# Sixteen of the 64 transposes of a batch's exponentials moved from TensorE to SyncE's DMA queue

## The edit

The four (part, expert) blocks of both token groups of quarter 0, 16 blocks of 128x128 float16 (32 KB) for each batch, are transposed by 16 DMA transfers from `expl_parts` to `expl_t`, issued by SyncE once the first quarter's exponentials are there and the mix of the previous batch is done. TensorE's groups 0 and 1 and their two copies go away; the other six groups stay, with the counts of their semaphores adapted. `mix(b, 0)` waits for the 16 transfers, and so does the first writing of the next batch's exponentials.

```diff
+            for b in range(B):
+                if b:
+                    sp.wait_ge(s["mix"], 2 * b)
+                sp.wait_ge(s["exp_lo"], NQ * b + 1)
+                for e in range(4):
+                    for part in range(2):
+                        for j in range(2):
+                            sp.dma_start(expl_t[:, part, e, j * P:(j + 1) * P], expl_parts[:, part, j, e * P:(e + 1) * P], transpose=True).then_inc(s["etd"], 16)
             for i in range(NT):
                 sp.wait_ge(x["acc"], NA * (i + 1))
...
                 pe.wait_ge(s["exp_lo"], NQ * b + q + 1)
-                if g >= 2:
-                    pe.wait_ge(s["et_act" if j else "et_dve"], NQ * b + q)
+                if g >= 4:
+                    pe.wait_ge(s["et_act" if j else "et_dve"], (NQ - 1) * b + q - 1)
                 elif b:
                     pe.wait_ge(s["so_dve"], NQ * b)
...
                 if q == 0:
-                    pe.wait_ge(s["et_dve"], NQ * (b + 1))
-                    pe.wait_ge(s["et_act"], NQ * (b + 1))
+                    pe.wait_ge(s["et_dve"], (NQ - 1) * (b + 1))
+                    pe.wait_ge(s["et_act"], (NQ - 1) * (b + 1))
...
             def mix(b, q):
                 pe.wait_ge(s["so_dve"], NQ * b + q + 1)
                 if q == 0:
+                    pe.wait_ge(s["etd"], 16 * 16 * (b + 1))
                     pe.wait_ge(s["div"], NQ * (b + 1))
...
                 ahead(0)
-                transposes(b, 0)
-                transposes(b, 1)
                 conditioned(block_keys)
...
                 if b:
                     act.wait_ge(s["den"], NQ * b)
-                    act.wait_ge(s["et"], 2 * NQ * b)
+                    act.wait_ge(s["et"], 2 * (NQ - 1) * b)
+                    act.wait_ge(s["etd"], 16 * 16 * b)
...
                 in_(b, 0)
-                copy_t(b, 1)
                 copy_t(b, 3)
...
                 ahead(0)
-                copy_t(b, 0)
                 ahead(1)
                 copy_t(b, 2)
```

More of the change, by code:

```diff
@@ L1419, in phase_moe_experts @@
              ("load load_w load_b2 half ones beta seed seed_hi seed_in t stat var sd rstd shifted ident norm_d norm_a sq sqr l2 unit_t unit_hi unit_lo "
-              "log drained top max topc gt gr all below weight exp exp_hi exp_lo tok_hi tokw rowr rows et et_dve et_act "
+              "log drained top max topc gt gr all below weight exp exp_hi exp_lo tok_hi tokw rowr rows et etd et_dve et_act "
               "slot in_dve in_act den den_out hid div gelu out so_act so_dve mix x3 dve").split()}
@@ L1817, in copy_t @@
                     act.wait_ge(s["mix"], 2 * b)
-                act.wait_ge(s["et"], 2 * NQ * b + g + 1)
+                act.wait_ge(s["et"], 2 * (NQ - 1) * b + g - 1)
                 act.activation(expl_t[:, :, 4 * q:4 * q + 4, j * P:(j + 1) * P], bank[2 + j].bitcast(F16).rearrange("p (a e n) -> p a e n", a=2, e=4), ACT.Copy).then_inc(s["et_act"], 1)
@@ L2041, in copy_t @@
                     dve.wait_ge(s["mix"], 2 * b)
-                dve.wait_ge(s["et"], 2 * NQ * b + g + 1)
+                dve.wait_ge(s["et"], 2 * (NQ - 1) * b + g - 1)
                 dve.tensor_copy(expl_t[:, :, 4 * q:4 * q + 4, j * P:(j + 1) * P], bank[2 + j].bitcast(F16).rearrange("p (a e n) -> p a e n", a=2, e=4)).then_inc(s["et_dve"], 1)
```

## The computation

```python
logits = jnp.einsum('bnd,des->bnes', x_n, mu_n)
dispatch = jax.nn.softmax(logits, axis=1)
combine = jax.nn.softmax(logits.reshape(B, N, E * S), axis=-1)
slot_in = jnp.einsum('bnd,bnes->besd', x_ln, dispatch)
h = jax.nn.gelu(jnp.einsum('besd,edh->besh', slot_in, W1) + b1[None, :, None, :], approximate=False)
slot_out = jnp.einsum('besh,ehd->besd', h, W2) + b2[None, :, None, :]
out = jnp.einsum('bsd,bns->bnd', slot_out.reshape(B, E * S, D), combine)
```

## Where the time went without the edit

| | |
|---|---|
| time before, median of 3 | 905.87 us (905.21 to 906.52) |
| profiled execution, its own time | 905.53 us |
| its span | 903.8 us |
| TensorE busy (PE) | 830.4 us, 92% |
| VectorE / ScalarE / GpSimd busy | 553.1 / 388.6 / 179.6 us |
| share of DMA engines of SyncE's queue (q1) | 5.0% of the span |
| the 256 transposes (L1556), first and last start | 646.7 and 809.9 us |

### Its profile

How to read it: one execution, slowest core, us unless ns; L and a number is a source line. 1 busy time by engine, 2 the same in 40 slices (tenths; PEclk the granted TensorE clock), 3 DMA queues, 4 the chain that set the end, 5 groups by cost and what they waited for, 6 DMA issues and landing times. The chain is left out here.

```text
span 903.8 us, 31850 instructions
## 1 busy us (share of the span) xinstructions
PE 830.4 (92%) x13064; PEld 602.0 (67%) x13067; DVE 553.1 (61%) x2118; ACT 388.6 (43%) x1683; POOL 179.6 (20%) x365
## 2 busy tenths in 40 slices
PE   6677897899999999999999999977698999998998
PEld 4566544777787788778877887653366565766654
DVE  7999789655555554444444444456666666566487
ACT  5777566533333333333333333334535363653411
POOL 1000000022322236664222222236000000000100
PEclk9999799955555555555555555557799999999999
DMA  9400000000000000000000000012000000000000
GB/s 302 168 1 0 1 0 1 14 3 4 3 3 4 3 4 3 3 3 3 4 3 4 3 4 3 4 53 84 1 1 2 2 1 1 1 1 1 1 24 24
DMA packets 10443, 16.75 MB, mean 19 GB/s; under 512 B 2969, under 2 KB 8329, under 8 KB 9866
## 3 DMA queue, kind: packets, MB, share of 16 engines
q1 hardware_dynamic: 10152, 14.91, 5.0%
q10 hardware_dynamic: 162, 0.01, 0.0%
HBM read 13.87 MB, written 1.05 MB: 17 GB/s over the span
## 5 line engine op out<-in xcount | busy, mean ns | idle before, releaser
L1179 PEld LDWEIGHTS psum<-parts,w_hh_parts 128*128 128x128 f16 x8192 | 240.8, 104 | 91.6 <-DVE parts L1283 89.8
L1179 PE MATMUL psum<-parts,w_hh_parts 128*128 128x4 f16 (+1 forms) x8192 | 260.9, 168 | 4.4 <-DVE parts L1283 2.5
L1123 POOL TENSOR_SCALAR values<-hot,w_ih 128x256 f16<-128x256 f16 x256 | 122.2, 479 | 266.2 <-DVE parts L1287 217.3
L1221 PE MATMUL psum<-values,hot 128*128 128x256 f16 x512 | 170.2, 436 | 0.0
L1241 ACT ACTIVATE r_gate<-psum 128x8 f32<-128x8 f32 x256 | 46.1, 180 | 237.4 <-PE psum L1179 237.4
L1280 DVE TENSOR_TENSOR_SCAN n_in<-r_gate,psum 128x24 f32<-128x24 f32 x256 | 52.1, 203 | 124.9 <-ACT r_gate L1241 124.7
L1283 DVE TENSOR_TENSOR_SCAN parts<-k_gate,steps 128x24 f16<-128x24 f32 x256 | 54.6, 213 | 82.9 <-ACT steps L1248 82.9
L615 PE MATMUL psum<-w,w_ih_parts 128*128 128x64 f16 (+2 forms) x612 | 89.3, 306 | 0.7 <-PEq L627 0.7
L1221 PEld LDWEIGHTS psum<-values,hot 128*128 128x128 f16 x512 | 75.7, 181 | 0.0
L367 PE MATMUL psum<-hit,ones_bf 128*128 128x64 bf16 x1024 | 49.5, 201 | 17.8 <-DVE hit L482 17.7
L1246 ACT ACTIVATE k_gate<-psum 128x8 f32<-128x8 f32 x256 | 46.3, 181 | 37.5 <-PE psum L1179 0.2
(11 more groups left out here) (340 smaller groups left out, 1252.3 us busy)
## 6 DMA issues: line engine op xcount, KB each, us to landing
w<-in_w_dram SPq DMA_DIRECT2D x2, 1024.0 KB, 8.5
mu_unit<-in_mu_dram SPq DMA_DIRECT2D x1, 2048.0 KB, 15.7
bw<-in_bw_dram SPq DMA_DIRECT2D x2, 1024.0 KB, 18.7
moe_w<-in_moe_w_dram SPq DMA_DIRECT2D x2, 1024.0 KB, 6.2
x_tok<-in_x_dram SPq DMA_DIRECT2D x4, 256.0 KB, 3.4
x_chan<-in_x_chan_dram SPq DMA_DIRECT2D x1, 1024.0 KB, 8.8
out_dram<-junk SPq DMA_DIRECT2D x8, 128.0 KB, 1.7
w_ih<-in_w_ih_dram SPq DMA_DIRECT2D x1, 768.0 KB, 6.9
```

Of the source, the lines that this page charges most:

```text
L1123: pool.tensor_scalar(values[:, pair % RING, part, :], k.hot[:, 1, n, :], gated_parts[:, part, n, e:e + 1], 0.0, ALU.mult, ALU.add).then_in ...
L1179: return pe.matmul(out, w, state, start=False, stop=last, skip_group_check=True)
L1221: p = pe.matmul(bank[SPARSE_BANK[c]][:, 0:D], k.hot[:, 0, n, c * P:(c + 1) * P], values[:, pair % RING, part, :], start=(n == 0 and part = ...
```

## Expected

TensorE was taken to set the pace in the four expert batches. Savings of 2.7 + 1.3 + 1.4 = 5.4 us from 905.9 us, with a little back, gave 900.8 us, range 899.0 to 922.0.

## Measured

Change in run time: -0.65%.

| | before | changed |
|---|---|---|
| median | 905.87 us (5 runs, 904.01 to 906.52) | 899.65 us (5 runs, 898.18 to 900.75) |
| profiled execution, its own time | 905.53 us | 898.18 us |
| its span | 903.8 us | 896.4 us |
| TensorE busy | 830.4 us | 822.7 us |
| VectorE / ScalarE busy | 553.1 / 388.6 us | 550.2 / 384.9 us |

The ratio is 0.9935, with a 95% interval of 0.9919 to 0.9952: 6 us faster, between 4.3 and 7.3. In a second comparison on one chip, with 24 runs of the kernel before, it was 0.9937 (0.9914 to 0.9960).

The account below looks back on a forecast made before the run.

Parts of the forecast that it names:

- The transposes' queue time: TensorE's queue, batches 0, 1 and 2: removing 16 transposes saves 0.9 us in each, 2.7 us in the sum.
- The wait for the copies to free their banks: Transposes 2 and 3 no longer wait for copies of 0 and 1: 0.73 us in batch 1, 1.4 us over the batches.
- The last batch: Batch 3: the 16 transposes take 1.8 us, but a product behind them waits for VectorE's copy, so 1.3 us counted.
- little back: Unitemised allowance for time given back, set against the 5.4 us saving from 905.9 us in forecasting 900.8 us.
- The copies saved on VectorE and ScalarE: Copies spared on these two engines ran in TensorE's shadow and were claimed to be worth nothing more.
- The transfers fit into the window: SyncE's 16 transfers per batch, before the first product with expert outputs: some 36 us available; any overlap ends them well in time.
- The forecast's worst case: Transfers don't overlap, 2.8 us each, 44.8 us per batch; TensorE stands some 7 us before each mix, near 931 us; slower: 0.31.

## Afterwards

### Why the prediction was right, and where its terms were off

The main cause is that TensorE, which sets the pace of the experts' stage, no longer makes 16 of a batch's 64 transposes and no longer waits for the copies of these 16 before it makes the next group; the transfers that took their place ran behind its other work. In batches 1 and 2, at a granted clock of 1.00 in both profiles of either kernel, this cut a batch from 50.15 to 48.58 us. The kernel went from 905.87 to 899.65 us, 6.2 us less, where 5.4 us were summed up and, with 0.3 us given back, 900.8 us foretold.

- **The transposes' queue time, 0.9 us in each of batches 0 to 2.** It held in batches 1 and 2. With the 16 transposes put back but not copied out, the stretch they lie in grew from 6.95 to 7.85 us, by 0.90 us. Batch 0 begins at a reduced clock that differs between profiles (0.60 to 0.86 from 640 to 645 us), so the term was not read there. Over all runs that kernel took 901.83 us against 899.38 us for the changed one; its ratio to the kernel before was 0.9975 (0.9957 to 0.9993), so by totals the size of this term is known only roughly.
- **The wait for the copies to free their banks, 1.4 us in all.** The wait was rightly found, but undersized. It was 0.88 us for each of batches 1 and 2, so 1.8 us: the record shows 0.73 us of idle time, and the starts lie 0.15 us further apart beyond that. With the transposes made again but not copied, the stretch was 7.85 us against 8.73 us before.
- **The last batch, 1.3 us.** The reason given was right: the product of block keys waits for a copy of VectorE (0.43 us idle), which the 16 transposes had hidden. The size was wrong, by more than double: it was 0.4 to 0.6 us. The 1.8 us from which it was taken are those of 16 transposes at a reduced clock; in a second profile of the same kernel, at the full clock, they took 1.05 us. There the step from the block sums to the keys is 3.68 us, against 3.27 us after the change. Between profiles that both have a reduced stretch (0.76 and 0.74), the way from the sums to the second quarter's products went from 7.16 to 6.59 us.
- **What the sum left nearly out.** The "little back" was 0.3 us in all. In each of batches 1 and 2 it was 0.2 us. The step before the mix, where TensorE has one more wait, grew from 1.00 to 1.15 us, and it was 1.16 us in a kernel without any transfers that waits there on a semaphore fired long ago; the turn of the batch adds 0.05 us. Before the last batch's mix the same wait cost nothing (0.96 us in both kernels). The 0.2 us nearly offset the undersized bank wait, so that 1.6 us forecast and 1.57 us measured for batches 1 and 2 agree better than their terms do.
- **The copies saved on VectorE and ScalarE are worth nothing but the bank wait.** With the copies gone and the transposes back, the rest of the batch took 41.65 us, as in the changed kernel (41.63) and no less than before (41.42), and the kernel took 2.5 us more than the changed one by the medians; had the relief of these engines been the gain, it would have stayed.
- **The transfers fit into the window.** They did, with room to spare: 16 were issued in 21.89 us of a window of 36 us from the end of the previous mix. That they overlap was taken from four plain loads, and 0.31 was left for a slower kernel. With the transfers left out altogether (a kernel whose output is wrong) a batch took 48.54 us against 48.58 us, so they cost next to nothing besides. The forecast's worst case, one after another at 2.8 us each, did not occur: each lands 2.4 us after its issue, but the next is issued 1.37 us after the one before. The 931 us named for that case don't follow from its numbers: 7.1 us for each of four batches on 900.8 us give 929 us, and with the 36 us that the saving leaves, 8.8 us for each, 936 us. With 32 transfers for each batch TensorE stood 4.8 to 9.1 us before each mix, because their issue alone took 43 us, and the kernel took 929.93 us. The window is thus what makes 16 a gain and 32 a loss.

Added at equal clock, the terms are 0.9 - 0.2 in batch 0 (an estimate from batches 1 and 2), 1.57 in each of batches 1 and 2 and 0.4 to 0.6 in the last: 4.2 to 4.4 us, where 5.1 us were foretold with what was given back. The two timed comparisons gave 6.2 and 5.4 us, with intervals that reach down to 4.3 and 3.6 us. What lies between was not traced to any work of the kernel. Executions of the kernel before alone spread from 899.2 to 907.75 us, and the granted clock of the last batch, 0.91 in one of its profiles and 1.00 in another, made 4.3 us of difference in that batch. So the chance of the clock suffices for the rest, but that it is the rest was not shown. The mechanism of the forecast was right; that its total comes so near the measured one is in part luck.

### What to carry to other kernels

In this kernel, work moved from the engine that sets the pace to a DMA queue was worth the pitch at which it stood in that engine's queue, plus the waits for buffers that went with it, less up to 0.2 us for each batch where that engine now waits once more. It was worth about half where what stood behind it in the queue was not ready yet. It was free as long as the number of transfers times the pitch of their issue, plus one landing, stayed under the time from when their source is ready to when their result is read. Count that product before moving more of the same: here 16 x 1.37 us fitted into 36 us and 32 x 1.34 us did not. Compare stretches in which both profiles have the same granted clock, make them long enough that a low stretch which only moved is in both, and don't read a change of a few microseconds from one pair of spans.

### What the runs showed of the hardware

- A DMA transpose of 128x128 float16 (32 KB) within the on-chip memory, issued by SyncE, is followed by the next after 1.31 to 1.37 us (16 in 20.96 to 21.89 us, 32 in 41.78 to 42.98 us); it lands 2.4 us after its issue (median). The Trainium skill, page VectorE: DVE Perf Modes, section The three transpose paths, gives 1309 ns for a 128x128 transpose of bf16 by DMA; the pitch measured here agrees with it. The same table in the Trainium skill gives 390 ns for TensorE; in this trace 16 of them took 0.90 us of its queue, 56 ns each, and the measurement decides what they are worth in a full queue.
- TensorE hardly felt 16 such transfers beside it: its batch was 48.58 us with and 48.54 us without them.
- Where TensorE had one more wait between two products, on a semaphore that had fired long before, the step was 1.15 to 1.16 us instead of 1.00 in batches 1 and 2, and 0.96 us with and without it in the last batch, behind idle times of 2.2 and 1.35 us.
- The granted clock of one stretch differs between executions of the same kernel. In the last batch its mean was 0.91 in one and 1.00 in another, which was 57.50 against 53.18 us; in the first of them TensorE had stood idle for 2.16 and 1.34 us shortly before the slow part, but in the other it had the same two waits (2.17 and 1.35 us) and stayed at 1.00. The waits alone therefore don't decide it.
